# Holding back the second group's weight blocks at the first group of a phase, in a Transformer layer on eight cores

**Trace summary.** One profiled execution on the slowest core, in us unless ns is written; L12 is line 12 of the kernel. 1 busy time (PEld: TensorE's weight loads), 2 busy tenths in 40 slices (PEclk: granted clock), 3 DMA queues, 4 the chain that ended last, 5 costly groups with the idle time before them and its releaser, 6 DMA issues.

```text
span 3640.7 us, 47961 instructions; the slowest of 8 cores (3625.1 to 3640.7 us)
## 1 busy us (share of the span) xinstructions
PE 3446.3 (95%) x16360; PEld 1548.0 (43%) x16360; DVE 2778.5 (76%) x2608; ACT 1076.4 (30%) x1188; POOL 411.7 (11%) x731
## 2 busy tenths in 40 slices
PE   4899999998999979999995999979999999989999
PEld 1344444443444424444444344434444444434444
DVE  3877787777878777777777878778787778777776
ACT  4222222221544421122114333322222222223332
POOL 1000000000222210000000222210000000001111
PEclk8999999999999989999995999989999999999999
DMA  9466556657788865665564688874444444477775
GB/s 162 151 190 196 174 180 188 195 181 258 248 281 264 282 217 194 206 205 189 186 207 160 203 269 269 286 244 181 186 168 190 197 187 170 183 257 268 262 253 182
DMA packets 138430, 770.78 MB, mean 212 GB/s; under 512 B 20779, under 2 KB 28976, under 8 KB 65616
## 3 DMA queue, kind: packets, MB, share of 16 engines
q1 hardware_dynamic: 78624, 570.51, 45.1%
q0 software_dynamic: 59568, 197.22, 18.2%
HBM read 681.70 MB, written 94.37 MB: 213 GB/s over the span
## 4 chain that ended last, share of the span: by engine, by line
PE 87%; DMA 5%; DVE 4%; issue 3%; ACT 0%; POOL 0%; DVEq 0%; another core or an unknown queue 0%; ACTq 0%; POOLq 0%
PE ps L544 86%; DMA T<-xp 3%; DVE Y L997 1%; DMA T<-xT 1%; DVE wcb L978 1%; PE ps L551 1%; DVE T L927 1%; DMA Y<-qkvD 0%; DVE smn L1262 0%; DVE mxb L1251 0%; POOL T L333 0%; DVE T L987 0%; DMA qkvD<-x 0%; ACT Y L792 0%; ACT wcb L758 0%
## 5 line engine op out<-in xcount | busy, mean ns | idle before, releaser
L544 PE MATMUL ps<-T,wcb 128*128 128x512 bf16 x8704 | 1934.5, 382 | 54.8 <-ACT sbuf L856 21.0
L978 DVE TENSOR_TENSOR wcb<-wst 128x2048 bf16<-128x2048 f32 x680 | 1550.2, 2285 | 30.9 <-DMA wst<-w_t 25.7
L544 PE MATMUL ps<-Y,wcb 128*128 128x512 bf16 x6528 | 1442.4, 381 | 35.6 <-DVE sbuf L1098 31.2
L544 PEld LDWEIGHTS ps<-T,wcb 128*128 128x128 bf16 x8704 | 849.9, 98 | 1103.2 <-issue 105.9
L544 PEld LDWEIGHTS ps<-Y,wcb 128*128 128x128 bf16 x6528 | 640.4, 98 | 816.4 <-issue 53.9
L758 ACT ACTIVATE wcb<-wst 128x2048 bf16<-128x2048 f32 x272 | 509.7, 1896 | 23.0 <-PE ps L544 23.0
L856 ACT ACTIVATE sbuf<-ps 128x512 f32<-128x512 f32 x272 | 161.5, 595 | 891.0 <-PE ps L544 882.7
L1098 DVE TENSOR_TENSOR sbuf<-sbuf,ps 128x512 f32<-128x512 f32 x136 | 93.5, 688 | 281.3 <-PE ps L544 281.3
L1085 DVE TENSOR_TENSOR sbuf<-sbuf,ps 128x512 f32<-128x512 f32 x136 | 93.5, 688 | 231.5 <-PE ps L544 231.5
L878 ACT ACTIVATE gb<-sbuf,b12sb 128x512 bf16<-128x512 f32 x64 | 46.2, 722 | 679.6 <-DVE sbuf L1132 679.6
L836 ACT ACTIVATE lnw<-xr 128x512 bf16<-128x512 f32 x120 | 75.0, 625 | 366.2 <-DVE xr L1144 197.6
(11 more groups left out here) (102 smaller groups left out, 1372.4 us busy)
## 6 DMA issues: line engine op xcount, KB each, us to landing
wst<-w_t SPq DMA_DIRECT2D x384, 1024.0 KB, 9.9
wst<-wq_t SPq DMA_DIRECT2D x64, 1024.0 KB, 8.7
wst<-wo_t SPq DMA_DIRECT2D x64, 1024.0 KB, 11.7
xr<-xT POOLq DMA_DIRECT2D x64, 256.0 KB, 4.9
x1T<-xr POOLq DMA_DIRECT2D x64, 256.0 KB, 6.7
wst<-wk_t SPq DMA_DIRECT2D x16, 1024.0 KB, 10.0
wst<-wv_t SPq DMA_DIRECT2D x16, 1024.0 KB, 8.5
xr<-x1T POOLq DMA_DIRECT2D x64, 256.0 KB, 4.6
```

Of the source, the lines that this page charges most:

```text
L544: mm = t.matmul(bank(G, k), wcb[:, q % RING, c, :], slab[k][:, c, :], start=(c == 0 and pos in (0, 1, 4, 5)), stop=(c == 15), skip_group_c ...
L978: v.tensor_tensor(wcb[:, q % RING], wblk(G, i0), wblk(G, i1), op).then_inc(cd, 1)
```

**Starting point.**

| | before |
|---|---|
| time, median of 3 | 3642.98 us (3642.51 to 3644.88) |
| the profiled execution | 3642.66 us; span 3640.7 us on its slowest core |
| spans of the 8 cores | 3625.1 to 3640.7 us |
| PE / DVE / ACT busy | 95% / 76% / 30% of the span |
| DMA | 770.78 MB, mean 212 GB/s |
| chain that ended last | PE 87%, DMA 5%, DVE 4%, issue 3% |

**Reference program.**

```python
def _L0_attn_ref(hidden_states, Wq, Wk, Wv, Wo):        # H = 32, KV = 8, D = 128
    q = (hidden_states @ Wq).reshape(B, S, H, D)
    k = (hidden_states @ Wk).reshape(B, S, KV, D)
    v = (hidden_states @ Wv).reshape(B, S, KV, D)
    ...
    scores = jnp.einsum('bshd,bstd->bsht', q, k) / scale
    attn = jax.nn.softmax(scores, axis=-1)
    out = jnp.einsum('bsht,bstd->bshd', attn, v).reshape(B, S, HS)
    return out @ Wo

def _L0_ffn_ref(x, w12, b12, w3, b3):
    x12 = jnp.einsum('bsk,mk->bsm', x, w12) + b12
    x1, x2 = jnp.split(x12, 2, axis=-1)
    x4 = jax.nn.silu(x1) * x2
    return jnp.einsum('bsm,nm->bsn', x4, w3) + b3

x = L0_attn_hidden_states                                # 4 x 2048 x 4096, float32
x = x + 0.5 * _L0_ffn_ref(_layernorm(x, axis=-1), w12, b12, w3, b3)
x = x + _L0_attn_ref(_layernorm(x, axis=-1), Wq, Wk, Wv, Wo)
x = x + 0.5 * _L0_ffn_ref(_layernorm(x, axis=-1), w12, b12, w3, b3)
```

**Modification.** In the loop that asks for the weights, at the first group of every phase but the very first, SyncE waits before it asks for blocks 0 and 1 of the second group. At the start of Q and of the second M it waits for the second part of slab 4 (`pm[4]`); at the start of the two output phases behind the hidden layer (AP, CP) for slab 4 (`pl[4]`); at the start of OO for the scores of the first attention block (`msc`). What SyncE issues later stands behind this wait as well. Nothing else is changed.

```diff
                 load(G, 3)
                 if G == 0:
                     sy.wait_ge(lx[7], 32)
+
+                if index(G) == 0 and PHASE[G] in PM:
+                    sy.wait_ge(pm[4], PM[PHASE[G]])
+                if index(G) == 0 and PHASE[G] in (AP, CP):
+                    sy.wait_ge(pl[4], PL[PHASE[G]])
+                if index(G) == 0 and PHASE[G] == OO:
+                    sy.wait_ge(msc, 1)
                 if G + 1 < NG:
                     early(G + 1)
```

**Forecast.** At the first group of a phase the kernel was taken to be bound by DMA, not TensorE. Terms 11 + 5 + 0 = 16 us, from 3643 to 3627 us, between 3616 and 3638.

**Effect.** Change in run time: -0.53%.

| | before | after |
|---|---|---|
| time | 3642.98 us (3641.1 to 3645.35) | 3622.98 and 3625.33 us |
| profiled execution, its span | 3642.66, 3640.7 us | 3622.98, 3621.4 us |
| spans of the 8 cores | 3625.1 to 3640.7 us | 3608.4 to 3621.4 us |
| DMA | 770.78 MB | 770.78 MB |
| PE / DVE / ACT busy | 3446.3 / 2778.5 / 1076.4 us | 3449.6 / 2778.1 / 1076.0 us |

The ratio is 0.9947 (95% interval 0.9926 to 0.9969), 19.3 us less of 3642.98 (11 to 27 us). In many executions of these kernels, the unchanged one among them and three of the five of the kernel after, the cores of a die (0 to 3 or 4 to 7) had a lower granted clock; they are left out, and as few were left for some kernels, the median span of undisturbed dies (all four cores at a clock of 0.966 or more) is given as well.

The account below looks back on a forecast made before the run.

Parts of the forecast that it names:

- The LayerNorm starts: Starts of Q and the second M: last plane lands about 6.4 us earlier; 5.5 us taken for each, 11 us.
- Where the blocks went: Behind the last plane, where nothing is moved for 14 us: the moved blocks land there, ahead of their casts.
- Attention: Start of OO: second group's blocks and two of the third held back, first tile's small loads gain 5 of 8.90 us.
- The starts behind the hidden layer: Two P starts: nothing gained, VectorE waits 10.2 us for the first group's own blocks, 1.0 us for the last plane.
- The expected collision: Two P starts: moved blocks meet the result loads and next two blocks, which may cost as much as they save.
- The way to a slower kernel: Two P starts: second group's four blocks land late, 5 us each, planes gain nothing: 3653 us; chance of slower 0.06.

**Why the prediction was right, and where it was off.**

Predicted were 3627 us; the kernel took 3623 to 3625 us, 19.3 us less than before by the ratio. A start of a phase is measured here from VectorE's first addition for the last group of the old phase to the one for the third group of the new, its first part to the one for the first group, its second part from there to the one for the second; times are medians of the eight cores. A gate is one of the waits that the change adds in SyncE's queue.

**The main cause.** At the starts of Q and of the second M the plane loads of the LayerNorm shared the 16 DMA engines with two weight blocks (2.10 MB). At Q these were asked for at 1279.1 us and cast only from 1339.7 us on, 60 us later (core 7). Held back until the last plane had landed, they let the planes land 6.3 us sooner (23.7 us from issue to landing instead of 30.0). With this gate alone the starts of Q and of the second M took 6.3 and 4.6 us less and the others stayed within 1 us; with one of the two blocks held back the first part at Q went from 67.3 to 64.1 us, with both to 60.9 (61.0 with the whole change). The gain follows the bytes.

**The LayerNorm starts.** The forecast worked with 6.4 us of transfer (2.10 MB at 330 GB/s) and took 5.5 us for each start, 11 in all. Measured were 4.4 and 4.8 us, 9.2 in all; the first parts gained 6.3 and 5.3, near the 5.5 of the forecast. What is missing at Q is in the second part: 18.1 us instead of 15.5. The last product of the new phase's first group, with a sum in `Y`, 16 matmuls, before (core 7) and after (core 5; start us, us, and the idle time before it):

```profile
1347.64 3.61 PE L544 MATMUL ps<-Y,wcb 128*128 128x512 bf16 x16 [3.99 <-DVE sbuf L1098]
```

```profile
1340.74 6.44 PE L551 MATMUL ps<-Y,wcb 128*128 128x512 bf16 x16 [3.52 <-DVE sbuf L1105]
```

and the stretch around it, after:

```profile
1334.00:1348.00 14.00, 10.48 (x36) 4.01 (x35) 12.72 (x13) 2.95 (x2) 0.90 (x1) 0.76 0.41 159
```

TensorE's clock was at its lower level, 1.2 GHz, for part of it (granted 0.76 over the stretch, 1.00 in the same stretch before), so the product took 2.8 us more. The second part took 15.5 us on five of the eight cores before and on one after. The gate at Q does not do this by itself: with it alone five cores again took 15.5 us (median 15.5), and without it, with only the gate at OO, the median was 17.2. Whether the other gates have a part in it is not shown.

**Where the blocks went.** The forecast said that they would fit into the idle stretch behind the planes, ahead of their casts. They did: 14 us that had moved nothing moved 2.23 MB, and from 1300 to 1350 us no core's VectorE or ScalarE waited for a block.

**Attention.** The forecast took 5 us; measured were 5.3, and 5.0 with that gate alone (181.0 to 176.0 us). TensorE's wait for the first tile fell from 19.1 to about 13 us. The size was right, but of the six blocks that the forecast named as cause only two are. The second group's blocks 0 and 1 have no part in it: with the gate moved behind them the start was as short (175.75 us), because they had landed by 1904.8 us in the kernel before, and the tile was asked for at 1917.3. The third group's two blocks have none either: without any gate SyncE asked for them only at 2025 us, when their slots were free. What crowded the tile were the second group's blocks 2 and 3, 2.10 MB asked for at 1913.6 us. The gate works through what would otherwise be asked for while it holds.

**The starts behind the hidden layer.** The forecast was zero for both, since VectorE waited 10.2 us for the first group's own blocks, asked for before the moved ones in the same queue. At the first P that wait stayed (8.2 to 10.7 us on the eight cores after, 8.6 to 10.7 before), and the start gained 0.7 us, and nothing (94.4 against 94.3 us) with this gate alone. The last P gained 2.2 us, 1.8 with this gate alone; this term was missed. The expected collision came too: the held blocks ran beside the loads of the residual, and ScalarE's longest wait for them at the first P was 11.9 us instead of 7.5 on the slowest core. It cost little. Core 7 before, then core 5 after, first P:

```profile
910.38 6.14 PE L544 MATMUL ps<-Y,wcb 128*128 128x512 bf16 x16 [5.11 <-DVE sbuf L1098]
```

```profile
900.00 4.97 PE L551 MATMUL ps<-T,wcb 128*128 128x512 bf16 x16 [5.58 <-ACT sbuf L863]
904.80 10.52 PE L551 MATMUL ps<-Y,wcb 128*128 128x512 bf16 x48
```

TensorE waits 5.58 us for ScalarE after the change, where it had waited 1.24; but before it then waited another 5.11 us for VectorE ahead of the group's last product, and now it does not. The product behind that one started at 916.4 us before and at 915.2 after. So the later result loads moved an idle time forward and did not add to it; that VectorE's chain of sums set the end in both is argued from this pair and not shown by a run.

The same shift explains part of the gain at the last P. The same product there, core 7 before and the idle time ahead of it, and the product on which TensorE waits instead with the gate at the two P starts alone (core 7 too):

```profile
3264.86 6.50 PE L544 MATMUL ps<-Y,wcb 128*128 128x512 bf16 x16 [5.23 <-DVE sbuf L1098]
```

```profile
3258.99 4.99 PE L546 MATMUL ps<-T,wcb 128*128 128x512 bf16 x16 [5.38 <-ACT sbuf L858]
3263.82 10.52 PE L546 MATMUL ps<-Y,wcb 128*128 128x512 bf16 x48
```

And the second parts of these two starts (the columns are busy us of PE, PEld, DVE, ACT, POOL; PEclk, DMA share, GB/s):

```profile
3260.74:3279.12 18.38, 14.26 (x53) 5.87 (x54) 15.24 (x16) 1.91 (x4) 4.32 (x8) 0.81 0.58 175
```

```profile
3265.47:3282.10 16.63, 16.63 (x79) 7.51 (x77) 15.15 (x16) 2.25 (x5) 4.32 (x8) 1.00 0.60 219
```

Before, TensorE stood idle for 5.23 us ahead of the last product and then ran it at the lower clock for part of the time (6.50 us for 16 matmuls instead of 3.61). With the gate the idle time and the fall of the clock both come earlier, and the second part runs at a granted clock of 1.00. In the five traces without this gate matmuls of the second part ran at the lower clock on all 40 cores (their longest took 0.63 us, where at the full clock it is 0.38), in the two with it on 2 of 16. By the means of the eight cores the second part takes 1.3 us less with this gate alone (17.5 to 16.2) and the first 0.2 us less, which is within the spread of the cores (46 to 51 us).

**The way to a slower kernel** (blocks landing after the combinations that need them, 5 us at each P start) did not come: at the P starts of the kernel after VectorE had at most two waits for blocks on each core, all of them over before the held blocks were even asked for, and by the medians no start was longer. The planes did gain, 20.1 us from issue to landing at the first P instead of 21.9 (slowest cores), though no start there shows it.

In sum 9.2 + 5.3 + 3.0 = 17.5 us by the starts (before rounding) against the 16 forecast. That the total came so close is in part luck: the LayerNorm term was 1.8 us too high, by TensorE's clock, and the term for the two P starts 3.0 us too low, in part by that clock too; the two misses partly cancel in the sum. The other 2 us to the measured 19.3 lie within its interval of 11 to 27 us and are not explained. The median spans of dies with a granted clock of 0.966 or more on all four cores say much the same: 11.0, 5.3 and 1.1 us less with each gate alone, 17.4 together. With all three they have a median of 3615.2 us, 17.2 less than the two dies of the profiled execution before (3631.6 and 3633.2 us), but 21.4 less than the 3636.6 us that the kernel before took on the chip of the single gates.

**What to carry to other kernels.**

Where the trace shows the DMA engines full up to a landing that releases the chain, and empty right behind it, look for transfers in the full stretch that are needed only later, and hold them with one wait on the semaphore of the urgent load: the gain is their bytes at the rate of that stretch, here 3.2 us for 1 MiB, as long as the next limit is further away. In an in-order queue the wait delays all that stands behind it, which may be the whole gain (attention here) or a new collision (the result loads); so list what is behind it with the time at which each would have been asked for, and check that each has slack. What has landed before the urgent load, or waits for a slot long after it, is not part of the gain: at attention that was four of six blocks. A wait that has grown is no loss while another engine's chain still ends later.

**What was not expected of the hardware.**

At the start of Q TensorE's clock falls once more on one of the last two products of the first group, on 54 of the 56 cores of the seven traces, and on which of the two differs from core to core: 16 matmuls took 3.61 us at the full clock and 4.9 to 6.5 us where it had fallen. On the product before the last this cost nothing, as TensorE's wait behind it was shorter (about 1 us instead of 3 to 4) and the second part took 15.5 or 15.6 us; on the last one the second part took 16.8 to 18.4 us. So 2 to 3 us in one part of a start may be the clock and not the change. The first parts, in which the planes land, repeated within 1 us (66.9 to 67.8 us in four runs without the gate at Q, 60.9 and 61.0 in two with it).
